# A decoder layer on one core: reciprocal sums ahead of a query tile's exponential, division ahead of that tile's sum

## The chip, the cores and the metric

The kernel runs on one core of a Trainium2 chip. The metric is the device time of one execution in microseconds, as the median of several runs. Five engines work side by side, each through its own list of instructions in order, and meet at semaphores: TensorE (PE; its weight loads are shown as PEld), VectorE (DVE), ScalarE (ACT), GpSimd (POOL) and SyncE (SP), which issues the transfers.

## The reference

The input `x` is (16, 64, 512) in f32. Three blocks follow one another, each with a residual sum and a layer norm.

```
x = layernorm(x + attention(x))          # 32 query heads, 8 key/value heads of 16, RoPE, causal mask
x = layernorm(x + linear_attention(x, ctx))
        q = softmax(Wq x over the 64 of a head) / 8;  k = softmax(Wk ctx over the 512 columns);  v = Wv ctx
        out = channel_norm(Wout (k v^T) q + b_out) * g
x = layernorm(x + experts(x))            # 16 experts, top 4 of each token, and one shared expert
```

In `attention` the weights are `softmax(q k^T / 4)` over the allowed keys: exponentials, divided by their sum. The kernel multiplies the values with the exponentials first and divides the result afterwards.

## The kernel before

The 16 sequences are worked off as 8 pairs of 128 tokens (`PAIRS = 8`). The first block of the program, the pair stage, does both attentions and the router's scores for all pairs; then come routing, the shared expert, the chosen experts and the last norm. The change is in the pair stage.

The pair stage is a software pipeline. `walk` (L218) calls, on every engine, `iteration(j, ...)` for j = -1, 0, 1, a hardware loop over j = 2 to 5, then 6, 7, 8, 9. One iteration holds the first attention of pair j + 1 (`attend`), the first half of the linear attention of pair j (`own`), its second half for pair j - 1 (`prev`), and the gate of pair j - 2 (`older`). It is cut into eight units u = 0 to 7. Each unit carries one of the eight 128x512 key tiles and one of the eight 128x512 query tiles of the linear attention, and beside them one piece of the other work. The order on each engine is written out by hand in these `iteration` functions; there is no planner. For j = -1 the first attention's steps come one unit earlier (`a_unit`), and there is no query tile in that iteration.

A query tile runs through this chain. PE: `q_product` (L480, matmuls L492 and L493 into `px`). DVE: `q_max` (L887), `q_less` (L893). ACT: `q_exp` (L685, in place in `q_e`). DVE, one unit later: `q_total`, which is a sum (L898) and a reciprocal (L903). POOL: `q_norm` (L1049), the division. PE, two units after the product: `q_turn` (L501). ACT: `q_tout` (L693). A key tile runs `k_product` (PE L442, L443), `k_max` (DVE L880), `k_exp` (ACT L665, an exponential and the read of its accumulator), `k_turn` (PE L451), `k_out` (ACT L674).

The first attention of pair j + 1 ends in units 6 and 7. PE multiplies values and ones with the exponentials in unit 6 (`weigh_values`, L403 and L406). On ACT `a_total` turns the sums into reciprocals: a logarithm (L631) and an exponential of its negative (L633), both 128x512, into `arec`. On DVE `o_norm` (L856) multiplies the unnormalized output in PSUM by `arec` and writes `o_t`. PE then runs `out_proj` (L413, eight matmul records of f32), the last step of its unit 7, right behind `turn_x2` (L528). DVE's `norm1_stats` (L863 and following) takes its result.

The next iteration opens on PE with `q_turn`, `k_product`, `k_turn`, `q_product`, and then `qkv` (L342), the projections of the next pair. `qkv` waits for both halves of the split input: the high half is written by ACT (`split_x`, L594, in unit 7 behind `q_exp`), the low half by POOL (`split_x`, L1062) after it. `split_c` (ACT L647, then POOL L1069) splits the context of a later pair in the same way; in unit 6 it stands on ACT behind `a_total`.

ACT's list in unit 6 is: `q_tout`, `k_out`, `root2` (L712, L714), `k_exp`, `q_exp`, `a_total`, `split_c`. DVE's list in unit 7 is: `q_total`, `o_norm`, `k_max`, `q_max`, `q_less`, `norm1_stats`; in front of it, as the last of unit 6, stands `norm2` (L939).

Of the kernel before, what the change touches and what calls it, by code (L numbers as in the profile page):

```python
# [50 lines left out]
def due(count):  # L51

    return not isinstance(count, int) or count > 0


def decoder_layer(nc, d):
    ctx = ExitStack()
    with ctx:
# [171 lines left out]
        def follows(j):  # L230

            return not isinstance(j, int) or j >= 0

        def a_unit(j, u):

            return u if follows(j) else u + 1

        def x_unit(j):

            return 7 if follows(j) else 2  # L240

        def q_tile(j, u, lag):

            v = u - 2 - lag
            return (j, v) if v >= 0 else (j - 1, v + 8)

        def q_runs(j, u, lag, own, prev):
            return own if u - 2 - lag >= 0 else prev
# [5 lines left out]
        def k_runs(u, attend, own):  # L254
            return attend if u >= 1 else own
# [10 lines left out]
        with nc.Block() as block:  # L266
# [322 lines left out]
            def _(act):  # L589
# [36 lines left out]
                def a_total(j):  # L626

                    act.wait_ge(s_pv, 2 * j + 2)
                    if due(j):
                        act.wait_ge(s_ot, j)  # L630
                    act.activation(arec[:].rearrange("p (b c) -> p b c", b=2), BACK[:, :, 256:512], ACT.Ln).then_inc(s_aln, 1)  # L631
                    act.wait_ge(s_aln, j + 1)
                    act.activation(arec[:], arec[:], ACT.Exp, scale=-1.0).then_inc(s_arec, 1)  # L633
# [23 lines left out]
                def k_exp(j, u):  # L657
                    b, dt = u // 4, u % 4
                    act.wait_ge(s_kmax, 8 * j + u + 1)
                    if due(8 * j + u - 1):  # L660
                        act.wait_ge(s_ktr, 8 * j + u - 1)
                    if u == 0:
                        if due(j):
                            act.wait_ge(s_krec, j)
                    act.activation(k_e[:, u % 2, :], pk[:, 0:512], ACT.Exp, bias=kmx[:, u:u + 1], scale=-1.0,  # L665
                                   accum_out=ksum[:, dt, b:b + 1]).then_inc(s_kexp, 1)
# [49 lines left out]
                def x2t_hi(j):  # L716
                    act.wait_ge(s_x2t, j + 1)
                    act.activation(xf_h[:, bass.ds(j, 1)].rearrange("p o c t -> p (o c t)"), pf[:], ACT.Copy).then_inc(s_xfh, 1)
# [23 lines left out]
                def iteration(j, attend, own, prev, older):  # L742
                    for u in range(8):
                        qj, qu = q_tile(j, u, 0)
                        tj, tu = q_tile(j, u, 2)
                        au = a_unit(j, u)
                        if older and u == 0:
                            x2t_hi(j - 2)
                        if attend and au == 1:
                            values(j + 1)  # L750
                        if own and u == 1:
                            split_x1(j, 0)
                        if attend and au == 2:
                            q_out(j + 1)
                        if attend and au == 4:
                            if not follows(j):
                                act.wait_ge(s_setg, SETG)
                            shift_out(j + 1)
                        if q_runs(j, u, 2, own, prev):
                            q_tout(tj, tu)  # L760
                        if prev and not own and u == 3:
                            split_shared()
                        if k_runs(u, attend, own):
                            k_out(*k_tile(j, u))
                        if prev:
                            if u == 5:
                                root_o(j - 1)
                            if u == 6:
                                root2(j - 1)
                        if own and u == 0:  # L770
                            root1(j)
                        if attend:
                            k_exp(j + 1, u)
                        if q_runs(j, u, 0, own, prev):
                            q_exp(qj, qu)
                        if attend == 2 and u == x_unit(j):
                            split_x(j + 2)
                        if older and u == 0:
                            score_out(j - 2)
                        if attend and u == 0:  # L780
                            split_c(j + 1, 1)
                        if own:
                            if u == 2:
                                split_x1(j, 1)
                            if u == 1:
                                kx_out(j)
                        if prev and u == 4:
                            if not due(j - 1):
                                act.wait_ge(s_setv, SETV)
                            centre(j - 1)  # L790
                        if attend:
                            if au in (4, 5):
                                a_exp(j + 1, au - 4)
                            if au == 6:
                                a_total(j + 1)
                        if attend == 2 and u == 6:
                            split_c(j + 2, 0)

# [9 lines left out]
            def _(dve):  # L808
# [43 lines left out]
                def o_norm(j):  # L852
                    dve.wait_ge(s_arec, j + 1)
                    if due(j):
                        dve.wait_ge(s_wo, j)
                    dve.tensor_tensor(o_t[:].rearrange("p r b q -> p b r q"),  # L856
                                      BACK[:, :, 0:256].rearrange("p b (r q) -> p b r q", r=REP),
                                      arec[:].rearrange("p (b r q) -> p b r q", r=REP, b=2), ALU.mult).then_inc(s_ot, 1)
# [82 lines left out]
                def x2t_lo(j):  # L941
                    dve.wait_ge(s_xfh, j + 1)
                    dve.tensor_tensor(xf_l[:, bass.ds(j, 1)].rearrange("p o c t -> p (o c t)"), pf[:],
                                      xf_h[:, bass.ds(j, 1)].rearrange("p o c t -> p (o c t)"), ALU.subtract).then_inc(s_xfl, 1)
# [38 lines left out]
                def iteration(j, attend, own, prev, older):  # L983
                    for u in range(8):
                        qj, qu = q_tile(j, u, 0)
                        tj, tu = q_tile(j, u, 1)
                        au = a_unit(j, u)
                        if older and u == 0:
                            x2t_lo(j - 2)
                        if attend and q_runs(j, u, 1, own, prev):  # L990
                            q_total(tj, tu)
                        if attend and au == 7:
                            o_norm(j + 1)
                        if own and u == 0:
                            k_sums(j)
                        if attend:
                            k_max(j + 1, u)
                        if q_runs(j, u, 0, own, prev):
                            q_max(qj, qu, not attend)
                        if not attend and q_runs(j, u, 1, own, prev):  # L1000
                            q_total(tj, tu)
                        if q_runs(j, u, 0, own, prev):
                            q_less(qj, qu, not attend)
                        if own and u == 6:
                            m_out(j)
                        if prev and u == 6:
                            norm2(j - 1)
                        if own and u == 0:
                            norm1(j)
                        if attend:  # L1010
                            if u == 0 and follows(j):
                                rotate(j + 1)
                            if au == 1:
                                key_blocks(j + 1)
                            if au in (2, 3):
                                a_max(j + 1, au - 2)
                            if au == 3:
                                a_shift(j + 1)
                            if au == 7:
                                norm1_stats(j + 1)  # L1020
                        if prev and not own and u == 3:
                            split_shared()
                        if prev and u == 5:
                            norm2_stats(j - 1)
# [928 lines left out]
```

## Time and profile before

| | us |
|---|---|
| median of 3 runs | 689.93 (688.51 to 690.32) |
| the profiled execution | 688.08 |
| its span from first to last instruction | 686.2 |
| mean granted TensorE clock | 0.957 of full speed |
| busy: PE, PEld, DVE, ACT, POOL | 604.9, 380.5, 490.2, 428.3, 242.1 |

The profile's page gives such busy times for the whole span. Its table of 40 slices shows TensorE at nine tenths in nearly all slices of the pair stage. The pair stage lasts until about 430 us of the span; attention's logarithm L631 starts at 44.76, 86.81, 130.71, 175.37, 220.06, 264.75, 309.45 and 353.81 us, once for each pair. Behind a row of the timeline stands in brackets how long the engine sat idle before it, and which instruction released it. The ends of matmuls are modelled, so distances from start to start tell more of PE than durations.

### The profile page before, as it was taken

The page shows a single profiled execution, that of the slowest core. Times are in us where ns is not written, and L with a number is a line of the kernel's source. Part 1 is how long each engine was busy: PE and PEld are TensorE (multiplying, and loading weights), DVE is VectorE, ACT ScalarE, POOL GpSimd, SP SyncE. Part 2 cuts the span into 40 slices and gives each one's busy share as a digit, 9 for nine tenths or more (in the row PEclk, how much of TensorE's full clock was granted, in tenths as well). Part 3 has the DMA queues.
Part 4 walks back from the last instruction along what each step waited for, and adds up shares of the span by engine and source line. Part 5 has one row for each costly group of instructions (what it writes and reads, how often), then busy time and mean ns, then how long its engine had stood idle before and what let it go on. Part 6 is the DMA issues. An engine that isn't in the chain of part 4 may idle for free. (4 is left out here: it accounts for less than half of the span.)

```text
span 686.2 us, 13492 instructions
## 1 busy us (share of the span) xinstructions
PE 604.9 (88%) x4340; PEld 380.5 (55%) x4340; DVE 490.2 (71%) x916; ACT 428.3 (62%) x822; POOL 242.1 (35%) x223
## 2 busy tenths in 40 slices
PE   2688999999999999999996675889999999999996
PEld 0444555554545555555552231468788888888542
DVE  3534786796896877968776564888878777677566
ACT  2455666866668667766674343456787787777324
POOL 2111333332341332423314120044667666664300
PEclk9899999999999999999998756899999999999998
DMA  9101010020110200100100200448999889997393
GB/s 312 50 16 47 1 47 15 2 63 16 32 31 15 61 15 31 31 15 15 32 1 1 107 15 22 185 147 310 323 333 325 303 305 319 321 317 227 117 424 133
DMA packets 25281, 87.22 MB, mean 127 GB/s; under 512 B 5214, under 2 KB 5854, under 8 KB 20512
## 3 DMA queue, kind: packets, MB, share of 16 engines
q1 hardware_dynamic: 18592, 68.18, 28.5%
q0 software_dynamic: 6656, 18.62, 8.6%
q8 instruction: 18, 0.29, 0.2%
q14 instruction: 15, 0.12, 0.1%
HBM read 74.20 MB, written 14.42 MB: 129 GB/s over the span
## 5 line engine op out<-in xcount | busy, mean ns | idle before, releaser
L1049 POOL TENSOR_TENSOR q_e<-q_e,qrec 128x512 f32<-128x512 f32 x64 | 66.8, 1043 | 165.2 <-DVE qrec L903 158.7
L1690 DVE SCALAR_TENSOR_TENSOR w_l<-gu_raw,w_h 128x1024 f16<-128x1024 f32 x52 | 61.5, 1222 | 38.7 <-ACT w_h L1453 38.7
L1845 POOL DMA_INDIRECT y_rows<-ysb,at_y x52 | 70.6, 1357 | 26.1 <-issue 15.1
L1837 POOL DMA_INDIRECT xg<-x_rows,at_x x52 | 51.0, 981 | 75.4 <-DVE at_x L1720 34.3
L898 DVE TENSOR_REDUCE qsum<-q_e 128x8 f32<-128x512 f32 x64 | 43.3, 676 | 26.3 <-ACT q_e L685 25.9
L693 ACT ACTIVATE x_q<-px 128x512 f32<-128x512 f32 x64 | 38.0, 594 | 38.2 <-PE pf L514 26.2
L501 PE MATMUL px<-ident,q_e 128*128 128x128 f32 x256 | 43.7, 296 | 18.9 <-POOL q_e L1049 18.6
L665 ACT ACTIVATE k_e<-pk,kmx 128x512 f32<-128x512 f32 x64 | 44.1, 689 | 23.5 <-DVE kmx L880 23.2
L685 ACT ACTIVATE q_e<-q_e 128x512 f32<-128x512 f32 x64 | 40.3, 630 | 28.9 <-DVE q_e L893 28.9
L1453 ACT ACTIVATE w_h<-gu_raw 128x1024 f16<-128x1024 f32 x52 | 51.8, 1045 | 0.8 <-DMA gu_raw<-wgu_dram 0.5
L501 PEld LDWEIGHTS px<-ident,q_e 128*128 128x128 f32 x256 | 29.6, 147 | 38.3 <-POOL q_e L1049 26.0
L674 ACT ACTIVATE k_t<-pk 128x512 f32<-128x512 f32 x64 | 38.2, 597 | 18.0 <-PE pf L466 9.5
L880 DVE TENSOR_REDUCE kmx<-pk 128x1 f32<-128x512 f32 x64 | 43.4, 678 | 7.5 <-PE pk L443 7.4
L887 DVE TENSOR_REDUCE qmx<-px 128x8 f32<-128x512 f32 x59 | 40.2, 681 | 7.0 <-PE px L493 6.8
L1069 POOL TENSOR_TENSOR cs<-ctx_st,cs 64x512 f16<-64x512 f32 x16 | 18.5, 1153 | 71.4 <-ACT cs L647 60.0
L893 DVE TENSOR_TENSOR q_e<-px,qmx 128x512 f32<-128x512 f32 x59 | 40.6, 688 | 3.8 <-PE px L501 1.2
L451 PEld LDWEIGHTS pk<-ident,k_e 128*128 128x128 f32 x256 | 32.4, 143 | 12.4 <-issue 0.5
L451 PE MATMUL pk<-ident,k_e 128*128 128x128 f32 x256 | 39.1, 276 | 0.0
L413 PE MATMUL pa<-wo,o_t 128*128 128x512 f32 x64 | 29.6, 605 | 6.5 <-DVE o_t L856 6.5
L442 PE MATMUL pk<-cs,xwk_h 128*128 128x512 f16 x64 | 24.7, 386 | 11.9 <-ACT k_e L665 10.9
L514 PE MATMUL pf<-x_q,m_t 128*64 128x512 f32 x128 | 34.1, 681 | 0.8 <-ACT x_q L693 0.8
L1727 DVE SCALAR_TENSOR_TENSOR w_l<-dn_raw,w_h 128x1024 f16<-128x1024 f32 x26 | 31.7, 1217 | 2.0 <-ACT w_h L1482 2.0
(314 smaller groups left out, 1498.0 us busy)
## 6 DMA issues: line engine op xcount, KB each, us to landing
gu_raw<-wgu_dram SPq DMA_DIRECT2D x26, 1024.0 KB
dn_raw<-wdn_dram SPq DMA_DIRECT2D x26, 512.0 KB, 6.5
y_at<-y_rows SPq DMA_DIRECT2D x3, 1024.0 KB, 16.8
xt_st<-xt_dram SPq DMA_DIRECT2D x8, 256.0 KB, 2.8
ctx_st<-ctx_dram SPq DMA_DIRECT2D x8, 256.0 KB, 2.6
x_st<-x_dram SPq DMA_DIRECT2D x8, 256.0 KB, 2.8
ctxt_st<-ctxt_dram SPq DMA_DIRECT2D x8, 256.0 KB, 2.7
x_rows<-xres SPq DMA_DIRECT2D x8, 256.0 KB, 2.0
```

Of the source, the lines that this page charges most:

```text
L451: mm = pe.transpose(pk[:, 512 + 128 * t:640 + 128 * t], k_e[:, u % 2, 128 * t:128 * t + 128], ident[:])
L501: mm = pe.transpose(px[:, 512 + 128 * t:640 + 128 * t], q_e[:, u % 2, 128 * t:128 * t + 128], ident[:])
L665: act.activation(k_e[:, u % 2, :], pk[:, 0:512], ACT.Exp, bias=kmx[:, u:u + 1], scale=-1.0, accum_out=ksum[:, dt, b:b + 1]).then_inc(s_kex ...
L685: act.activation(q_e[:, u % 2, :], q_e[:, u % 2, :], ACT.Exp, scale=1 / WS).then_inc(s_qexp, 1)
L880: dve.tensor_reduce(kmx[:, u:u + 1], pk[:, 0:512], AX.X, ALU.min).then_inc(s_kmax, 1)
L893: dve.tensor_tensor(q_e[:, u % 2, :].rearrange("p (h d) -> p h d", d=XD), q_source(u, two), qmx[:, u, :].unsqueeze(2).to_broadcast([128, X ...
L898: dve.tensor_reduce(qsum[:, u, :], q_e[:, u % 2, :].rearrange("p (h d) -> p h d", d=XD), AX.X, ALU.add).then_inc(s_qsum, 1)
L1049: pool.tensor_tensor(q, q, qrec[:, u, :].unsqueeze(2).to_broadcast([128, XH, XD]), ALU.mult).then_inc(s_qnorm, 1)
L1453: act.activation(w_h[:, s, lo:hi], gu_raw[:, s, lo:hi], ACT.Copy, scale=WS).then_inc(s_guh, 1)
L1690: dve.scalar_tensor_tensor(w_l[:, s, lo:hi], gu_raw[:, s, lo:hi], WS, w_h[:, s, lo:hi], ALU.mult, ALU.subtract).then_inc(s_gul, 1)
L1837: pool.indirect_dma_start(xg[0:LANES, q], None, x2_rows, bass.IndirectOffsetOnAxis(ap=at_x[0:LANES, column:column + 1], axis=0)).then_inc( ...
L1845: pool.indirect_dma_start(y_rows, bass.IndirectOffsetOnAxis(ap=at_y[0:LANES, q:q + 1], axis=0), ysb[0:LANES, q], None, bounds_check=B * S ...
```

## The change

On ACT, in unit 6 of the first attention, `a_total(j + 1)` moves from behind `q_exp` to in front of it. On DVE, in unit 7, `o_norm(j + 1)` moves from behind `q_total` to in front of it. No instruction is added, removed or altered. Where an iteration has no query tile at that place (j = -1), the order stays as it was, so seven of the eight pairs are touched.

```diff
@@ ACT iteration
                         if attend:
                             k_exp(j + 1, u)
+                        if attend and au == 6:
+                            a_total(j + 1)
                         if q_runs(j, u, 0, own, prev):
                             q_exp(qj, qu)
...
                             if au in (4, 5):
                                 a_exp(j + 1, au - 4)
-                            if au == 6:
-                                a_total(j + 1)
@@ DVE iteration
                         if older and u == 0:
                             x2t_lo(j - 2)
+                        if attend and au == 7:
+                            o_norm(j + 1)
                         if attend and q_runs(j, u, 1, own, prev):
                             q_total(tj, tu)
-                        if attend and au == 7:
-                            o_norm(j + 1)
                         if own and u == 0:
                             k_sums(j)
```

## Rows read from the trace of the kernel before

**Rows 1.** Busy time by engine of one stretch (start:end, length, busy, records; clock, DMA).

```profile
180.00:260.00 80.00, 75.38 (x494) 41.76 (x493) 62.38 (x112) 54.40 (x117) 26.12 (x25) 1.00 0.11 33
```

**Rows 2.** PE's waits of one period, 177 to 221.7 (total us, times, longest).

```profile
PE pk L442 <- ACT k_e L665: 0.9, 2, 0.6
PE px L501 <- POOL q_e L1049: 0.9, 1, 0.9
PE pa L413 <- DVE o_t L856: 0.7, 1, 0.7
```

**Rows 3.** Timeline of PE around unit 7 (start, duration, what).

```profile
176.09 0.60 PE L528 MATMUL pf<-ident,x_st 128*128 128x128 f32 x4
177.41 3.70 PE L413 MATMUL pa<-wo,o_t 128*128 128x512 f32 x8 [0.72 <-DVE o_t L856]
180.95 0.60 PE L501 MATMUL px<-ident,q_e 128*128 128x128 f32 x4
181.39 0.38 PE L442 MATMUL pk<-cs,xwk_h 128*128 128x512 f16 x1
...
182.69 1.03 PE L342 MATMUL pa<-wqkv_h,xt_h 128*128 128x512 f16 x4
```

**Rows 4.** Timeline of DVE, the same stretch.

```profile
175.32 0.54 DVE L939 TENSOR_SCALAR x_st<-y,mv,rstd 128x512 f32<-128x512 f32 x1
175.77 0.68 DVE L898 TENSOR_REDUCE qsum<-q_e 128x8 f32<-128x512 f32 x1
176.57 0.20 DVE L903 RECIPROCAL qrec<-qsum 128x8 f32<-128x8 f32 x1
176.69 0.67 DVE L856 TENSOR_TENSOR o_t<-pa,arec 128x512 f32<-128x512 f32 x1
177.28 0.68 DVE L880 TENSOR_REDUCE kmx<-pk 128x1 f32<-128x512 f32 x1
```

**Rows 5.** Timeline of ACT, the same stretch.

```profile
173.96 0.19 ACT L665 ACTIVATION_READ_ACCUMULATOR k_e<-pk,kmx 128x1 f32 x1
174.84 0.63 ACT L685 ACTIVATE q_e<-q_e 128x512 f32<-128x512 f32 x1 [0.68 <-DVE q_e L893]
175.37 0.58 ACT L631 ACTIVATE arec<-pa 128x512 f32<-128x512 f32 x1
175.98 0.63 ACT L633 ACTIVATE arec<-arec 128x512 f32<-128x512 f32 x1
176.52 0.61 ACT L647 ACTIVATE cs<-ctx_st 64x512 f16<-64x512 f32 x1
...
179.85 0.61 ACT L594 ACTIVATE xt_h<-xt_st 128x512 f16<-128x512 f32 x1
```

**Rows 6.** Timeline of POOL, the same stretch.

```profile
177.30 1.15 POOL L1069 TENSOR_TENSOR cs<-ctx_st,cs 64x512 f16<-64x512 f32 x1 [3.53 <-ACT cs L647]
178.61 1.04 POOL L1049 TENSOR_TENSOR q_e<-q_e,qrec 128x512 f32<-128x512 f32 x1 [0.16 <-POOL cs L1069]
180.59 1.16 POOL L1062 TENSOR_TENSOR xt_l<-xt_st,xt_h 128x512 f16<-128x512 f32 x1 [0.94 <-ACT xt_h L594]
```

**Rows 7.** Timelines of PE and DVE: the first changed pair, and PE at the last.

```profile
88.83 3.70 PE L413 MATMUL pa<-wo,o_t 128*128 128x512 f32 x8 [1.13 <-DVE o_t L856]
...
86.16 0.68 DVE L917 SCALAR_TENSOR_TENSOR m_t<-pf,krec 128x512 f32<-128x512 f32 x1
...
355.83 3.70 PE L413 MATMUL pa<-wo,o_t 128*128 128x512 f32 x8 [0.70 <-DVE o_t L856]
```

**Rows 8.** Timelines of DVE and POOL: small DVE operations beside a POOL operation.

```profile
199.29 0.20 DVE L903 RECIPROCAL qrec<-qsum 128x8 f32<-128x8 f32 x1
199.49 0.69 DVE L880 TENSOR_REDUCE kmx<-pk 128x1 f32<-128x512 f32 x1
...
198.95 1.15 POOL L1076 TENSOR_TENSOR xs<-xres,xs 64x512 f16<-64x512 f16 x1 [2.46 <-ACT xs L653]
...
363.76 0.92 DVE L872 TENSOR_SCALAR xres<-y,mv,rstd 128x512 f32<-128x512 f32 x1
```

## The prediction

> **What bounds the kernel now.** I read the windows first. In 80 us from the middle of the pair stage the reader is to see PE busy 75.4, DVE 62.4, ACT 54.4, POOL 26.1, at a granted clock of 1.00 [rows 1]. TensorE bounds this stage, at its upper clock level (2.4 GHz), so an edit that touches only ACT and DVE can pay only where PE stands waiting for them. Next, PE's waits in one period of 44.69 us: it stands for a key tile's exponential (0.9 in two waits), for a query tile's division on POOL (0.9), and for attention's division `o_t` in front of `out_proj` (0.7) [rows 2]. The third is the wait that the edit aims at. Last, the timelines around that wait, engine by engine [rows 3 to 6]; the sum comes from them.
>
> PE starts `turn_x2` at 176.09 and `out_proj` at 177.41. The four f32 transposes take 0.44 from start to start where nothing waits (L501 at 180.95, L442 at 181.39) though their row says 0.60, so PE was free at 176.53 and lost 0.88, which is the 0.72 that the row shows plus the modelled end's 0.16 [rows 3]. `out_proj` starts 0.05 after `o_t` is written (176.69 + 0.67 = 177.36) [rows 3, 4]. `o_t` was late because DVE did the query tile's sum and reciprocal first, from 175.77 to 176.69 [rows 4], and because ACT did the query tile's exponential before attention's two (175.37 and 175.98, ended 176.61) [rows 5]. Either order alone would hold it.
>
> **The change, part by part.** No instruction is added, and no transfer is issued from the moved steps. Only starts move.
>
> ACT, unit 6. `a_total` now follows the read of `k_exp`'s accumulator at 173.96; on this engine the next operation starts about 0.10 after such a start, 174.06. Its sums are there: PE's `q_product`, whose result `q_exp` waits for, comes after `weigh_values` in PE's list, so the wait for `s_pv` ends before the wait that `q_exp` has always had. ACT sat idle for 0.68 here, for DVE's `q_less` [rows 5]. The spacings stay: logarithm to exponential 0.61, exponential to next 0.54 [rows 5]. So the logarithm starts at 174.06, the exponential at 174.67, `arec` is ready at 175.30 (before: 176.61), and `q_exp` starts at 175.21 in place of 174.84: 0.37 late, ended 175.84. `split_c` starts at 175.75, 0.77 early. The cost of the 0.37 is nothing, since DVE asks for this tile only after the moved division: see next.
>
> DVE, unit 7. `norm2` starts at 175.32, its follower 0.45 later. `o_norm` therefore starts at 175.77, with `arec` ready since 175.30, and ends at 176.44; before, 177.36, so it gains 0.92. `q_total`'s sum starts 0.60 later (the distance from `o_norm` to `k_max` in the old order, 0.59), at 176.37; the late exponential ended at 175.84, so 0.53 is left over. The reciprocal comes 0.80 after the sum, at 177.17, ending 177.37. `k_max` follows a reciprocal at 0.20 [rows 8], so at 177.37 in place of 177.28: 0.09 late [rows 4]. What is queued behind it, `q_max`, `q_less`, and on ACT `k_exp`, `q_exp` and `split_x`, moves by 0.09 too.
>
> POOL. `split_c` can start at about 176.53 (0.17 after ACT's half ends) and ends at 177.68; `q_norm` starts 0.16 behind it, at 177.84, as its reciprocal has been there since 177.37. It ended at 179.65 before and ends at 178.88 now [rows 6]. The query tile whose sum is put back is thus divided 0.77 earlier, not later, because POOL was held by `split_c` and not by the sum. `q_turn`, at 180.95 before, would be at 180.07: it finds its tile ready.
>
> PE. `out_proj` can start at 176.49 by `o_t` and at 176.53 by PE's own work: 0.88 earlier. What is late next? `qkv`, at 182.69, would come at 181.81. Its low half ended at 180.59 + 1.16 = 181.75, and with the 0.09 from `k_max` through ACT's 179.85 it ends at 181.84; with 0.05 to react, PE starts at about 181.89 or 181.90 [rows 3, 5, 6]. So a new wait of 0.09 opens in front of `qkv`, and 0.79 remains. `norm1_stats` waits for `out_proj` and moves with it, and so do the layer norm and the next `k_max`. The other two waits of rows 2 are fed by chains that begin behind PE's own contractions, later in the period; they keep their length and the period becomes shorter by 0.79.
>
> The seven pairs. Four have the loop's pattern (`out_proj` at 177.41, 222.10, 266.80 and 311.49, each with 0.72): 4 x 0.79 = 3.16. The second touched pair and the last have 0.70 of idle time [rows 7], so 0.86 at `out_proj`. In the second I take 0.85, since its `k_max` is later by about 0.02; the last has no `qkv` behind it: 1.71 together. The first touched pair has 1.13 [rows 7], so 1.29 with the same 0.16. There `o_norm` can start at 86.16 + 0.60 = 86.76 and ends 0.69 later at 87.45, in time for PE, which is free at 88.83 - 1.29 = 87.54. Both the old waits for `arec` and for the query tile's exponential vanish on DVE there, so `k_max` comes earlier too and feeds `qkv` in time: 1.29 (0.79 if that fails). Sum: 3.16 + 1.71 + 1.29 = 6.16.
>
> Not in the trace of before is how PE restarts when `o_t` arrives just in time. From the rows, `out_proj` takes 3.54 to the next start (177.41 to 180.95); the restart after a wait may be up to 0.08 of that, which would go or come at each of seven places, and may come back at four or five `qkv`. I take 0 and keep 0.5 either way.
>
> The profiled execution took 688.08; 688.08 - 6.16 = 681.9. It lies 1.85 below the median of the runs (689.93), so the median to expect is 689.93 - 6.2 = 683.7.
>
> **A rule weighed.** A DVE operation beside POOL is not always free here: L872 took 0.92 at 363.76 with a `q_norm` beside it [rows 8], against 0.54 for the same kind of operation in L939 [rows 4]. The small reciprocal and the sum into `k_max` were not longer beside POOL's L1076 (0.20 and 0.69) [rows 8]. The change puts POOL's `split_c` (176.53 to 177.68) beside the reciprocal at 177.17, which had no POOL operation beside it before. The Trainium skill, page "SBUF — State Buffer", section "SBUF: two separate sides", says that DVE and GpSimd share a port pair by an exclusive lock held for a whole instruction, taken by a DVE operation in a 2-port mode or with two SBUF inputs, and that the loser blocks fully; if the reciprocal counted as such, the first rival below would follow.
>
> **The rivals.** *The reciprocal is held until POOL's `split_c` has ended.* Then it starts at 177.68 instead of 177.17, and 0.51 goes through `k_max`, `k_exp`, `q_exp` and `split_x` into `qkv`: 0.79 falls to 0.28 in four pairs, and the first two give about 0.65 and 0.55. With the last, 1.12 + 1.20 + 0.86 = 3.2, median 686.7. For it: L872. Against it: the reciprocal at 199.29, untouched with POOL's operation running since 198.95 [rows 8]. More loosely, this case stands for any half of the gain lost to the ACT to POOL chain in front of `qkv`, whose slack the change uses up. Chance 0.17.
>
> *Nothing comes of it.* PE reaches `out_proj` sooner and then stands as long for the key tiles' exponentials or POOL's divisions in the next units, as if the period were set by a ring through ACT and DVE. Then 689.9. For it: after the change there are still 1.8 us of such waits a period [rows 2]. Against it: DVE's last act of the period, `norm1_stats`, waits for `out_proj` and moves with it; I find no ring that avoids PE, and PE is busy 94% [rows 1]. Chance 0.08.
>
> *Slower: attention's two activations hold the query tile.* If the logarithm gets its sums or its bank later than 174.06 by a time d, `q_exp` ends at 175.84 + d. From d = 0.53 on `q_total` waits, and with it `k_max` and the whole chain to `qkv`; from 0.53 + 0.79 = 1.32 on each period is longer than before. At d = 2, the price is 0.7 in each of six pairs, 4 us: 694. Against it: the sums come ahead of `q_product` in PE's list, and `q_exp`'s old start shows that this product was done and reduced by 174.84 [rows 5]. Chance 0.04.
>
> **How the numbers follow.** Forecast 0.71, half lost 0.17, nothing 0.08, slower 0.04. The forecast's own range is 682.3 to 685.3: 0.5 for the restarts and about 1 for a median of runs that spread from 688.5 to 690.3. To hold 8 in 10 it reaches towards the half-lost case: 682.2 to 687.0. A measurement of this kernel tells about 0.3% (2 us) from no change. Faster by more than that has the first case and most of the second, 0.84; within it 0.11; slower 0.05, the last rival and a rounding of the one before it.
>
> **What would show it.** In the changed trace: `out_proj` without idle time before it (under 0.1) in seven pairs; attention's logarithm directly behind `k_exp`'s accumulator read; `q_exp` 0.3 to 0.4 later against `k_exp`, and no wait of `q_total` for it; `qkv` with a short wait for POOL's `xt_l` of about 0.1; periods of 43.9 in place of 44.69; POOL's division 0.8 earlier against `norm2`. The prediction is wrong if `out_proj` still waits for `o_t`, if `qkv` waits for `xt_l` by 0.4 or more, or if the waits of rows 2 grow by what `out_proj` gains.

## The result and the profile after

The changed kernel takes 682.11 us, median of 6 runs (680.63 to 682.74), against 689.07 (687.09 to 690.32, 6 runs) before: ratio 0.9899, 95% interval 0.9881 to 0.9916. The forecast was 683.7, range 682.2 to 687.0. So the direction held, and the time lies 0.1 us under the lower end of the range. The three further executions of the kernel before brought its median from 689.93 to 689.07. The profiled execution took 682.48 with a span of 680.6; before, 688.08 and 686.2.

First PE's timeline around unit 7 of the first loop pass, which answers to [rows 3].

```profile
174.39 0.60 PE L528 MATMUL pf<-ident,x_st 128*128 128x128 f32 x4
174.83 3.68 PE L413 MATMUL pa<-wo,o_t 128*128 128x512 f32 x8
178.34 0.60 PE L501 MATMUL px<-ident,q_e 128*128 128x128 f32 x4
...
179.86 0.38 PE L493 MATMUL px<-xwq_l,xs 128*128 128x512 f16 x1
180.60 1.02 PE L342 MATMUL pa<-wqkv_h,xt_h 128*128 128x512 f16 x4 [0.36 <-issue]
```

`out_proj` follows `turn_x2` at 0.44 with no idle time; the 0.88 us is gone. But `qkv` (L342) now stands 0.36 us, which with the 0.16 of the modelled end is 0.52. The profile puts it down to "issue"; POOL's timeline shows what it was.

```profile
174.81 1.15 POOL L1069 TENSOR_TENSOR cs<-ctx_st,cs 64x512 f16<-64x512 f32 x1 [2.74 <-ACT cs L647]
176.12 1.04 POOL L1049 TENSOR_TENSOR q_e<-q_e,qrec 128x512 f32<-128x512 f32 x1 [0.16 <-POOL cs L1069]
179.34 1.16 POOL L1062 TENSOR_TENSOR xt_l<-xt_st,xt_h 128x512 f16<-128x512 f32 x1 [2.18 <-ACT xt_h L594]
```

`xt_l` ends at 180.50 and `qkv` starts 0.10 later. ACT and DVE, the same stretch, answering to [rows 4, 5]:

```profile
172.25 0.19 ACT L665 ACTIVATION_READ_ACCUMULATOR k_e<-pk,kmx 128x1 f32 x1
172.35 0.59 ACT L631 ACTIVATE arec<-pa 128x512 f32<-128x512 f32 x1
172.97 0.63 ACT L633 ACTIVATE arec<-arec 128x512 f32<-128x512 f32 x1
173.50 0.61 ACT L685 ACTIVATE q_e<-q_e 128x512 f32<-128x512 f32 x1
```

```profile
174.06 0.68 DVE L856 TENSOR_TENSOR o_t<-pa,arec 128x512 f32<-128x512 f32 x1
174.67 0.67 DVE L898 TENSOR_REDUCE qsum<-q_e 128x8 f32<-128x512 f32 x1
175.46 0.20 DVE L903 RECIPROCAL qrec<-qsum 128x8 f32<-128x8 f32 x1
176.01 0.69 DVE L880 TENSOR_REDUCE kmx<-pk 128x1 f32<-128x512 f32 x1 [0.34 <-issue]
```

The other waits of the period kept their length, so PE did not lose there what it gained at `out_proj` (PE's waits of one later period, 219.14 to 263.18; compare [rows 2]):

```profile
PE pk L442 <- ACT k_e L665: 0.9, 2, 0.6
PE px L501 <- POOL q_e L1049: 0.9, 1, 0.9
```

The moved steps start as worked out. One distance is new: from the reciprocal to `k_max` it is 0.55 us here, where 0.20 was expected [rows 8]. In the later passes of the loop it is 0.28:

```profile
219.78 0.20 DVE L903 RECIPROCAL qrec<-qsum 128x8 f32<-128x8 f32 x1
220.06 0.69 DVE L880 TENSOR_REDUCE kmx<-pk 128x1 f32<-128x512 f32 x1
```

Read from `out_proj` to `out_proj`, the periods are (before, after): 42.03 and 40.74; 43.90 and 42.99; 44.68 and 43.79; 44.69 and 44.31; 44.70 and 44.04; 44.69 and 44.05; 44.34 and 43.70. The fourth holds the first pass's wait in front of `qkv`. Sum of the differences: 5.41 us. The first of them compares like with like: from the first `out_proj` to the transpose L501 three quarters into that period both kernels take 26.11 us (46.80 to 72.91 and 47.31 to 73.42), and all of the 1.29 lies behind it. The two profiled executions differ by 5.6 us; what lies outside these periods has another cause (below).

### The profile page after: what moved, and what is told of

It reads as the page before. It is cut to its first block and busy times, and to the rows that moved or that the text cites. A ratio compares the mean times of both kernels' runs of the same rounds, so it can differ in the third digit from the quotient of the medians.

```text
span 680.6 us, 13492 instructions
## 1 busy us (share of the span) xinstructions
PE 604.2 (89%) x4340; PEld 380.3 (56%) x4340; DVE 490.4 (72%) x916; ACT 427.6 (63%) x822; POOL 243.2 (36%) x223
## 5 line engine op out<-in xcount | busy, mean ns | idle before, releaser
L501 PE MATMUL px<-ident,q_e 128*128 128x128 f32 x256 | 44.2, 299 | 18.8 <-POOL q_e L1049 18.5
L501 PEld LDWEIGHTS px<-ident,q_e 128*128 128x128 f32 x256 | 29.9, 149 | 38.3 <-POOL q_e L1049 25.9
L1485 ACT ACTIVATE xg_h<-pa 128x384 f16<-128x384 f32 x52 | 22.8, 488 | 15.5 <-PE pa L1361 15.5
```

Source lines behind the costliest of these rows:

```text
L501: mm = pe.transpose(px[:, 512 + 128 * t:640 + 128 * t], q_e[:, u % 2, 128 * t:128 * t + 128], ident[:])
```

## The experiments

Each kernel differs from the one before or the changed one by the few lines shown. Besides the times, the profiles are compared by stretches: A, up to the start of the first `out_proj`; B1, to the second; B, from the second to the eighth (six periods); C, from there to the copy of the router's scores that follows the pair stage; D, the rest. The medians come from different series, each with its own executions of the kernel before: act_only, dve_only, both_again and xfirst against 689.07 (23 executions), pad1, pad3, pool_late and kfirst against 687.88 (17), before_again and the last three against 689.38 (7). The ratios below compare within a series.

| kernel | A | B1 | B | C | D | median us |
|---|---|---|---|---|---|---|
| before | 46.80 | 42.03 | 267.00 | 69.51 | 260.86 | 689.07 |
| before_again | 46.81 | 42.05 | 267.02 | 69.60 | 260.92 | 688.23 (1 run) |
| act_only | 47.09 | 41.69 | 267.13 | 67.00 | 260.89 | 688.65 |
| dve_only | 48.31 | 41.87 | 268.12 | 67.66 | 261.14 | 689.54 |
| changed | 47.31 | 40.74 | 262.88 | 68.82 | 260.85 | 682.11 |
| both_again | 47.83 | 40.74 | 262.79 | 68.94 | 260.90 | 682.60 |
| xfirst | 47.97 | 39.06 | 261.60 | 66.96 | 260.91 | 681.73 |
| pad1 | 48.45 | 39.06 | 262.96 | 68.87 | 260.86 | 684.07 |
| pad3 | 47.46 | 40.75 | 268.12 | 67.09 | 261.08 | 688.10 |
| pool_late | 48.92 | 40.73 | 262.98 | 67.49 | 260.88 | 682.86 |
| kfirst | 46.88 | 40.74 | 262.49 | 68.99 | 260.90 | 682.88 |
| fill_ramp | 45.43 | 39.05 | 262.81 | 69.75 | 260.96 | 679.56 |
| fill_all | 45.74 | 39.06 | 262.89 | 61.94 | 260.47 | 672.18 |
| best | 46.25 | 39.06 | 261.60 | 61.94 | 260.55 | 671.08 |

**Either move alone.** act_only makes only ACT's move, dve_only only DVE's.

```diff
 act_only, against before
                             k_exp(j + 1, u)
+                        if attend and au == 6:
+                            a_total(j + 1)
...
-                            if au == 6:
-                                a_total(j + 1)
 dve_only, against before
-                        if attend and q_runs(j, u, 1, own, prev):
-                            q_total(tj, tu)
                         if attend and au == 7:
                             o_norm(j + 1)
+                        if attend and q_runs(j, u, 1, own, prev):
+                            q_total(tj, tu)
```

> Only ACT's move is made: a_total in front of q_exp; o_norm stays behind q_total. Theory (the gain needs both moves, because either order alone holds o_t): q_exp starts 0.37 us later, q_total then waits about 0.1 for it, o_norm and out_proj come about 0.1 later; out_proj keeps 0.7 to 0.85 us of idle time in front of it in the loop; time 0 to 1 us above before. Rival (ACT's order alone made o_t late): out_proj loses its wait and the time falls by 5 us or more.

> Only DVE's move is made: o_norm in front of q_total; a_total stays behind q_exp. Theory: o_norm starts when arec is ready, about 0.9 us after DVE is free, as early as before within 0.05; the sum, the reciprocal and k_max come about 1.0 us later, the low half of the input is ready about 1.0 us later and qkv waits a little; time 0 to 2 us above before. Rival (DVE's order alone made o_t late): out_proj loses its wait, time 5 us or more below before.

Measured against before: act_only 1.0001 (0.9982 to 1.0020), dve_only 1.0020 (1.0001 to 1.0039). The two timelines, PE of act_only, then DVE of dve_only:

```profile
175.93 0.60 PE L528 MATMUL pf<-ident,x_st 128*128 128x128 f32 x4
177.34 3.70 PE L413 MATMUL pa<-wo,o_t 128*128 128x512 f32 x8 [0.81 <-DVE o_t L856]
```

```profile
176.64 0.54 DVE L939 TENSOR_SCALAR x_st<-y,mv,rstd 128x512 f32<-128x512 f32 x1
177.97 0.69 DVE L856 TENSOR_TENSOR o_t<-pa,arec 128x512 f32<-128x512 f32 x1 [0.79 <-ACT arec L633]
178.58 0.68 DVE L898 TENSOR_REDUCE qsum<-q_e 128x8 f32<-128x512 f32 x1
```

With ACT's move alone `out_proj` waits 0.81 instead of 0.72, and the loop's period is 44.78. With DVE's alone `o_norm` waits 0.79 for `arec`, all behind it is late, and the period is 44.92. Both rivals fall: neither order alone made `o_t` late, and half of the change is worth nothing or a little less.

**The changed kernel again.**

> The changed kernel once more, on the chip and in the rounds of the others. If the sum from the trace (6.2 us, of which the loop gives 0.65 a period as measured) is the whole gain, the difference to before is 5.6 to 6.6 us; if the larger difference of the first medians (7.0 us) is real, it is above 6.6. The profile shows the same starts as the changed kernel's first profile within 0.1 us from out_proj of pair 1 to out_proj of pair 7, and how far the first out_proj (47.3 us) and the stretch behind the last out_proj scatter by themselves.

The ratio is 0.9914 (0.9884 to 0.9944). B1 repeats exactly, B and D within 0.1 us, C differs by 0.1 and A by 0.5. So in both profiled executions the change does the same in the stage, and they differ mostly in front of it.

**Is `qkv`'s wait the low half?** xfirst moves ACT's split of the next input in front of `k_exp` in unit 7.

```diff
+                        if attend == 2 and u == x_unit(j) and follows(j):
+                            split_x(j + 2)
                         if attend:
                             k_exp(j + 1, u)
...
-                        if attend == 2 and u == x_unit(j):
+                        if attend == 2 and u == x_unit(j) and not follows(j):
                             split_x(j + 2)
```

> The changed kernel, and on ACT in unit 7 the split of the next input (split_x) in front of k_exp and q_exp instead of behind them, where ACT sits idle 1.1 us for DVE's k_max. Theory (after the change qkv waits for POOL's low half, which hangs on k_max, k_exp, q_exp and split_x): the low half is ready about 1 us earlier, qkv starts 0.4 to 0.5 us earlier in each period, the loop's period falls from 44.04 to 43.5, and the time by 2.0 to 2.5 us against the changed kernel. Rival (the 0.36 us in front of qkv are something else than the wait for the low half, such as the loop's register work): no change within 0.5 us.

The wait is gone (PE and POOL of xfirst; PE ran through at 0.22 from product to `qkv`), so the "issue" of the profile was the wait for `xt_l`:

```profile
178.84 0.38 PE L493 MATMUL px<-xwq_l,xs 128*128 128x512 f16 x1
179.06 1.03 PE L342 MATMUL pa<-wqkv_h,xt_h 128*128 128x512 f16 x4
```

```profile
176.10 1.16 POOL L1064 TENSOR_TENSOR xt_l<-xt_st,xt_h 128x512 f16<-128x512 f32 x1
```

The period is 43.79, in the first pass too, 0.90 under before: the whole of the 0.88 and a little more. But my size was wrong. I had taken the first pass's wait (0.36 in the row) for every pass; in the others it is 0.25 (44.04 - 43.79). B falls by 1.28, which is 0.52 + 3 x 0.25, not by 2.0 to 2.5. By the measured times xfirst has 0.9903 (0.9877 to 0.9929) against before, which can't be told from the changed kernel's 0.9914 in the same series; that it is faster rests on B.

**The third rival's threshold.** pad1 and pad3 put copies of 128x512 on ACT between `a_total` and `q_exp`; their results are never read.

```diff
                         if attend and au == 6:
                             a_total(j + 1)
+                            for i in range(N):                       # N = 1, 3
+                                act.activation(pad[:, i, :], wo[:, i, :], ACT.Copy)
```

> The changed kernel with one more 128x512 copy on ACT (of a weight, into a tile that nobody reads) between a_total and q_exp. The third rival's threshold, by the prediction: up to 0.53 us of delay of q_exp are free. The copy adds 0.5 to 0.6 us. Theory (q_exp has that slack since q_total stands behind o_norm): the loop's period grows by 0 to 0.1 us over 44.04. Rival (the delay goes through at once): the period grows by 0.5 us.

> As pad1, with three copies, 1.6 to 1.8 us. Theory: q_total waits about 1.1 to 1.2 us for q_exp, k_max, k_exp, the second q_exp and split_x come as much later, qkv waits for the low half; out_proj still does not wait. The period becomes 45.1 to 45.3 us, longer than before the change (44.69), and the time is 6 to 8 us above the changed kernel, so about that of before or 1 us over it. Rival (the moved query tile is off the path at any delay): period below 44.3, time within 1 us of the changed kernel.

pad1: 0.52 of delay, period 44.07 against 44.04, so it was free. pad3: 1.56 of delay, and on DVE the sum waits for it:

```profile
220.61 0.68 DVE L859 TENSOR_TENSOR o_t<-pa,arec 128x512 f32<-128x512 f32 x1
222.25 0.69 DVE L901 TENSOR_REDUCE qsum<-q_e 128x8 f32<-128x512 f32 x1 [0.97 <-ACT q_e L686]
```

The period is 45.10, that is 1.06 over the changed kernel's and 0.41 over before's, and B is 1.1 over before's; the time can't be told from before's (0.9991, 0.9967 to 1.0015), and it is 5.5 over both_again's 682.60, of another series, where I had expected 6 to 8. `q_exp` thus had the 0.53 us of slack of the prediction, and the slower rival's mechanism is real; this kernel was not near its threshold.

**What holds `k_max`?** pool_late takes POOL's `split_c` away from beside the reciprocal, to behind `q_norm`; kfirst puts `k_max` in front of `q_total`.

```diff
 pool_late, POOL, against the changed kernel
                         if q_runs(j, u, 1, own, prev):
                             q_norm(tj, tu)
+                        if attend == 2 and u == 7:
...
+                            split_c(j + 2, 0)
+                            pool.wait_ge(s_cl, 2 * j + 5)
...
-                            if u == 6:
...
-                                split_c(j + 2, 0)
 kfirst, DVE, unit 7, against the changed kernel
                             o_norm(j + 1)
+                        if kfirst:
+                            k_max(j + 1, u)
                         if attend and q_runs(j, u, 1, own, prev):
                             q_total(tj, tu)
...
-                        if attend:
+                        if attend and not kfirst:
                             k_max(j + 1, u)
```

> The changed kernel, with POOL's half of split_c for the later pair behind q_norm in unit 7 instead of in front of it, so that it no longer runs beside the reciprocal and k_max's start. From the reciprocal's start to k_max's is 0.55 us in the loop's first pass and 0.28 in the later ones, against 0.20 in other units. First rival of the prediction (POOL's operation holds it): both fall to 0.20. Theory (it is the DVE's own issue, instructions not yet there in the first pass and register work behind a short operation): 0.55 and 0.28 stay within 0.03, period 44.04 within 0.1.

> The changed kernel, with k_max of unit 7 in front of q_total on DVE, so that o_norm is followed by k_max, the sum, the reciprocal and q_max. If the extra distance behind the reciprocal belongs to the place (a short operation that cannot cover the issue of the next), it moves to q_max and the period stays at 44.04 within 0.1, the first pass at 44.31. If it belongs to k_max, q_max comes 0.08 us earlier (0.35 in the first pass), and so do the low half and qkv: periods of 43.96 and 43.96. Time within 1 us of the changed kernel in both cases.

pool_late, DVE, then POOL:

```profile
177.17 0.20 DVE L903 RECIPROCAL qrec<-qsum 128x8 f32<-128x8 f32 x1
177.72 0.69 DVE L880 TENSOR_REDUCE kmx<-pk 128x1 f32<-128x512 f32 x1 [0.35 <-issue]
```

```profile
177.46 1.04 POOL L1049 TENSOR_TENSOR q_e<-q_e,qrec 128x512 f32<-128x512 f32 x1 [3.67 <-DVE qrec L903]
178.76 1.15 POOL L1069 TENSOR_TENSOR cs<-ctx_st,cs 64x512 f16<-64x512 f32 x1 [0.26 <-POOL q_e L1049]
```

No POOL operation runs beside the reciprocal's start, none ends near 177.72, and the 0.55 stands, as does the 0.28 in the later passes; the period is 44.05. So the first rival is excluded: POOL held nothing. By the Trainium skill, page "SBUF — State Buffer", section "SBUF: two separate sides", only a DVE operation in a 2-port mode or with two SBUF inputs would have been held; the trace agrees, in that the reciprocal kept its 0.20 beside `split_c` at 175.46. Whether the reciprocal counts as such an operation no run shows.

In kfirst a later pass reads:

```profile
217.83 0.68 DVE L856 TENSOR_TENSOR o_t<-pa,arec 128x512 f32<-128x512 f32 x1
218.43 0.68 DVE L880 TENSOR_REDUCE kmx<-pk 128x1 f32<-128x512 f32 x1
219.03 0.67 DVE L898 TENSOR_REDUCE qsum<-q_e 128x8 f32<-128x512 f32 x1
219.94 0.20 DVE L903 RECIPROCAL qrec<-qsum 128x8 f32<-128x8 f32 x1 [0.23 <-DVE qsum L898]
220.06 0.67 DVE L887 TENSOR_REDUCE qmx<-px 128x8 f32<-128x512 f32 x1
```

The extra time has gone to neither place that I expected, but in front of the reciprocal: 0.91 from the sum (1.17 in the first pass), 0.80 before. The period is 43.95 (44.22 in the first pass), 0.09 better; the time, 0.9924 (0.9894 to 0.9954), is the changed kernel's. So the extra 0.08 to 0.11 (0.35 to 0.37 in the first pass) belongs neither to the reciprocal nor to `k_max`: in the changed kernel it stands in front of `k_max`, in kfirst in front of the reciprocal, both times the fourth operation that DVE runs in unit 7. In other units of the loop `k_max` follows the reciprocal at 0.20, and in the unrolled pairs, unit 7 included, at 0.12. The expectation for pool_late had a theory of two parts, instructions that are not there yet in the first pass, and register work behind a short operation. The second does not account for this: in kfirst the operation in front is the sum of 0.67, and in the changed kernel's first pass the trace has DVE's small register and semaphore steps done by about 175.60, while `k_max` starts at 176.01. The first part no run tests, so the cause of the distance stays open.

**Why do executions differ, and where is the rest?** The table shows where: A spans 46.8 to 48.3 among before, act_only, dve_only and changed, whose orders up to there are the same; C is 67.0 to 67.7 in some of the kernels without extra matmuls and 68.8 to 69.6 in the others; D stays within 0.3 among them. In the two kernels that were profiled twice, B and D stay within 0.1. In B1 of the changed kernel and of xfirst the same `qkv` reads, in this order:

```profile
55.08 1.55 PE L342 MATMUL pa<-wqkv_h,xt_h 128*128 128x512 f16 x4
56.43 1.91 PE L342 MATMUL pa<-wqkv_l,xt_h 128*128 128x512 f16 x4
58.13 1.39 PE L342 MATMUL pa<-wqkv_h,xt_l 128*128 128x512 f16 x4
```

```profile
55.75 1.03 PE L342 MATMUL pa<-wqkv_h,xt_h 128*128 128x512 f16 x4
56.61 1.03 PE L342 MATMUL pa<-wqkv_l,xt_h 128*128 128x512 f16 x4
57.47 1.03 PE L342 MATMUL pa<-wqkv_h,xt_l 128*128 128x512 f16 x4
```

That is 1.68 us of B1, and it is TensorE's clock: in the changed kernel the granted clock is at its lower level (1.2 GHz) here, 55.4 to 58.8 us, after PE had stood idle for 2.34 in front of the key product at 54.22; in xfirst it is at 1.00 here and was at 0.50 from 37.6 to 40.8, in the ramp. It had the same idle time of 2.34 in front of that product, so this idle time alone does not decide it. The Trainium skill, page "TensorE: Matmul & The Clock Gate", section "What's actually happening", has the clock at one of two levels; the trace of the changed kernel agrees, since a stretch inside such an episode reads 0.50 (26 to 30 us) and others 1.00. In the three series 47 executions of the kernel before were timed: those with a mean clock of 0.955 took 689.8 us in the mean (21), with 0.957 688.1 (13), with 0.960 686.5 (10); three had other values. C has two lengths by the same cause. Where it is 68.8 us or more, the trace shows an episode at 0.50 that starts 8.3 to 9.4 us behind the last `out_proj`; in act_only, dve_only, xfirst, pad3 and pool_late (67.0 to 67.7) this one is missing, and the later ones are there. fill_ramp and fill_all give PE something to do where it waits.

```diff
+                def fill(out, n):
+                    for _ in range(n):
+                        pe.matmul(out, wqkv_h[:, 0, 0:128], wqkv_h[:, 0, 0:512], start=True, stop=True)
 fill_ramp: 6, 12, 3, 4 and 9 of them in front of waits of iterations -1 and 0
+                        if not follows(j) and u == 1:
+                            fill(px[:, 0:512], 12)
...
 fill_all: as well, in the iterations without a first attention
+                        if isinstance(j, int) and j >= PAIRS - 1 and q_runs(j, u, 2, own, prev):
+                            fill(pa[:, 0:512], 5)
                         if q_runs(j, u, 2, own, prev):
                             q_turn(tj, tu)
```

> The kernel before, profiled once more, to tell what differs between executions of one kernel. Theory (the scatter of 685 to 690 us is the granted clock in the ramp up to the first out_proj, at the first qkv of the loop's lead-in, and behind the last out_proj, where PE idles): from the second out_proj to the eighth it takes 267.0 us again within 0.2, from the last pair's end to the end of the program 260.9 within 0.2; what differs from the first profile by up to 3 us lies in front of the second out_proj and behind the eighth. Rival (scatter all over, transfers or waits in the loop): the stretch of 267.0 differs by over 0.5 us.

> The changed kernel with 34 extra f16 matmuls of 512 columns (products of a constant, never read) where PE waits in the first two iterations: 6 before the first turn_qk, 12 before the second key product, 3, 4 and 9 before later waits. Theory (PE's idling in the ramp brings the clock down to 1.2 GHz for some us at one place or another): the clock of the stretch 22 to 62 us stays at 1.00, the first qkv of the lead-in takes 1.03 us a group in place of up to 1.9, the second out_proj starts at 84.5 to 86.5 us in place of 88.05; time 1 to 3 us below the changed kernel. Rival (the clock falls whatever PE does there, or the filling gets in the way): second out_proj at 88 or later, no gain.

> As fill_ramp, and 5 more such matmuls in front of each query tile's turn in the iterations behind the last first attention, where PE waits 1 to 4 us for POOL. Theory: the clock from the last out_proj to the end of the pair stage rises from 0.73 to over 0.9 and this stretch falls from 68.8 us to 65 to 67; time another 2 to 3 us below fill_ramp. Rival (that stretch is set by the chain through DVE, ACT and POOL whatever the clock): 68.8 within 0.5, or longer by the filling.

> fill_all with split_x in front of k_exp in unit 7 (as in xfirst). Theory: the gains add up, loop period 43.79, the stretch from second to eighth out_proj 261.6 us, time 1.3 us below fill_all and 4 to 6 us below the changed kernel. Rival: as in fill_all.

before_again repeats the first profile of before in all stretches within 0.1, so it confirms B and D and shows nothing of the differences that it was meant to show. fill_ramp has 679.56, and its four executions lie within 0.4 us (679.40 to 679.81), where 23 of before in one series spread over 5. A and B1 are 3.6 us shorter than in the changed kernel's profile. C gained nothing, as nothing was filled there. It is 69.75, like before's and 0.9 longer than the changed kernel's, though the order of the steps is the changed one: the first episode starts here 9.4 us behind the last `out_proj` (9.2 and 9.3 in the two profiles of before, 8.3 and 8.4 in the two of the changed kernel). So the 0.7 by which C differs between before and changed goes with the place of the clock's fall, not with the change. fill_all has 672.18 (0.9766, 0.9737 to 0.9795). Its stretch C against that of the changed kernel (start:end, length, busy, records; clock, DMA):

```profile
350.93:419.75 68.82, 43.86 (x208) 20.13 (x207) 38.39 (x74) 28.05 (x52) 16.53 (x17) 0.73 0.10 35
```

```profile
347.69:409.63 61.94, 46.38 (x268) 22.02 (x267) 38.51 (x74) 28.04 (x52) 16.53 (x17) 0.94 0.10 39
```

PE is busy 2.5 us more, with 60 more records, and the stretch is 6.9 us shorter at a clock of 0.94. I had expected 2 to 4. PE's waits for POOL's division in that stretch fell from 13.2 to 5.2 us in all; part of that is no gain, since the extra matmuls fill time in which PE would have waited. How the 6.9 us come about, by faster matmuls on PE or by the chain through DVE, ACT and POOL that they feed, was not separated. best adds xfirst: 671.08 (0.9750, 0.9722 to 0.9777), the fastest kernel of the study, 18 us under before's 689.38; B is 261.60 as in xfirst.

## Why the prediction was right in its steps and wrong in its range

- *PE waits for `o_t`, and either order alone holds it.* Right: act_only and dve_only give nothing, both together take the wait away in seven pairs.
- *ACT: `q_exp` 0.37 late, free up to 0.53.* Right: from the accumulator's read it is 1.25 us now (172.25 to 173.50) and was 0.88 (173.96 to 174.84) [rows 5], so 0.37. A further 0.52 was free, 1.56 was not.
- *DVE: `o_norm` 0.92 early, `k_max` 0.09 late.* The first is right. `k_max` is 0.17 late in the later passes and 0.44 in the first, by the distance behind the reciprocal.
- *A new wait of 0.09 in front of `qkv`, 0.79 left.* The place is right (xfirst), the size is not: 0.25 and 0.52, which leaves 0.65 in three periods and 0.38 in one. Two terms of it were mis-sized: the distance behind the reciprocal, 0.08 longer (0.35 in the first pass), and 0.10 instead of 0.05 from `xt_l`'s end to `qkv`. The prediction named a wait of 0.4 or more here as a sign of being wrong; at one place of four it is reached, by 0.52 from start to start (0.36 in the row).
- *1.29 and about 0.86 in the unrolled pairs.* 1.29, 0.91, 0.89: right.
- *Sum 6.16.* B1 and B give 5.41. The four periods of the loop's pattern gave 0.38 + 0.66 + 0.64 + 0.64 = 2.32 where 3.16 was worked out, 0.84 short; the other three gave 3.09 where 3.00 was worked out. That is the 0.75 that the stretches lack. The medians differ by more, 6.96 (689.07 to 682.11) and 6.47 in the later series, and the means of all timed executions by 6.3 (688.6 over 53 of before, 682.3 over 12 of the changed kernel). That this is near 6.16 is in part luck: 5.41 is what the traces show of the change. Between the two profiled executions the rest is 0.5 lost in A and 0.7 gained in C, and the latter goes with the clock (fill_ramp). Why the means differ by about 0.9 more than the stage shows, the runs don't settle.

The step that failed is the last of the part-by-part working: "It lies 1.85 below the median of the runs (689.93), so the median to expect is 689.93 - 6.2 = 683.7", and with it "about 1 for a median of runs". The trace's own sum, 681.9, stood just ahead of it, and is 0.2 from the measured 682.11, with luck, since its 6.16 was 0.75 too large for the stage. The three runs shown were not a base that deserved the 1.85: with six the median was 689.07, and over 53 executions it is 689.05, their mean 688.6, with single executions from 685.2 to 690.4. Of the 1.6 us by which the forecast was too high, 0.9 is this base (689.93 to 689.07), and 0.8 is that the medians of six differ by 6.96 and not 6.2, which is scatter and not a larger gain in the stage. The scatter goes with the granted clock, in two stretches where PE idles. The page shows both (the clock row has 9, 8 at its start and 8, 7, 5, 6 in the drain, and the stretch of the drain reads 0.74); I read the clock only for the stretch that the change touches, 1.00, and so took the scatter for a shift of the base. The lower end of the range, 1.5 us under the forecast, was then too near.

## What to carry to other kernels

When an operation waits for a result that two in-order queues have each put behind something else, moving it on one queue alone shows nothing or a loss; move it on both, and then look for the next arrival, which here took back 0.25 us of the 0.88 removed, and 0.52 once. Convert a sum from a trace into a time through the execution that the trace is of, and ask what differs between executions before choosing another base: the mean clock beside every run told it here. And where TensorE stands idle in a ramp or a drain, try matmuls that nobody reads in front of its waits: here they were worth 10 us of 682, more than the reordering.

## What the runs showed of the hardware

- The granted clock of TensorE fell after idle time of PE in the ramp and in the drain, and made the work behind it slower, at a place that differed between executions: four matmuls that take 1.03 us took 1.91. 34 unread matmuls in the ramp kept the stretch from 22 to 62 us at 1.00 and brought the scatter of four executions down to 0.4 us.
- On DVE, `k_max` followed a 0.20 us reciprocal at 0.20 us in most units of the hardware loop, at 0.12 in unrolled code. At one place of the loop it was 0.28 (0.55 in the loop's first pass). With another order there (kfirst) the extra time stood in front of another operation at the same place of the list.
